# Two small weight loads issued one turn earlier on the sync engine's queue in an eight-core graph network kernel

## The chip, the cores and the metric

The kernel runs on the 8 cores of one Trainium2 chip. Each core runs the same program and computes the first half of the network for all 64 batches; its own 8 batches stand first in its copy of the input. The metric is device time in microseconds (us) of the slowest core.

## The reference

`x` is 64 batches of 128 nodes with 128 features, and `adj` one 128x128 adjacency matrix for all. Four layers follow one another, each with a residual sum and a layer norm:

```python
x = layernorm(x + attention(x, W, adj))               # 4 heads, masked softmax
x = layernorm(x + gcn3(x, W[3], adj, bias))           # adj's diagonal, upper and lower part
x = layernorm(x + mlp_bn(x, adj, W1, g1, W2, g2))     # A_hat x, W1, batch norm, relu, W2, batch norm
x = layernorm(x + gcn_lstm(x, adj, Wg, Wih, Whh))     # two graph layers, four short LSTMs
```

The batch norms run over all 64 x 128 tokens, which is why every core computes the first stages for all batches.

## The kernel before, in words

The first block (span about 0 to 276 us) treats the 64 batches in 16 groups of 4. For a group, TensorE (PE) computes `queries`, `keys` and `values` from `xt_in`, the transposed input. Products of fp32 precision are made of a high and a low part: ACT rounds the high part (`q_high`, `k_high`), DVE or POOL subtracts it to get the low one (`k_low`, `q_low`). DMAs then move these parts into per-head layouts, `q_pairs` and `k_head`: `lay_queries` (line 525) issues 2 moves of 128 KB, `lay_keys` (line 513) 4 moves, of 64 KB without and 128 KB with both parts. For each batch, `scores` on PE, `max` on DVE, `exp` on ACT, `transpose`, `probs_high`, `probs_low`, `attend` and `attention_out` follow. Then for the group: `first_sum` on POOL (line 1119) adds `xg`, the input in natural layout; statistics and norm make `x1`; PE runs `aggregate` (line 594, with `adj3_hi` and `adj3_lo`), `mix` (with `w_l1`), `neighbours` and `hidden` (with `w1t_hi` and `w1t_lo`).

The order on each engine is written out by hand in tables, `FILL_*` for the first five groups (lines 373 to 441), `TURN_*` for the loop and `DRAIN_*` for the end. An engine works strictly in its order and waits on semaphores. `keep_clock` (line 92) are idle matmuls of PE at fixed places.

Two such orders matter here:

- POOL: `xt_high(3)`, `late_split`, `first_sum(0)`, `xt_low(3)`, `x1_rstd(0)`, `x1_apply(0)`, ... (lines 434 and 435). `late_split` (line 1175) makes `adj3_hi`, `adj3_lo`, `w1t_hi` and `w1t_lo` in four instructions (lines 1178, 1179, 1181, 1183). Ahead of them it waits for both loads of the semaphore `mlp1_loaded`. `xt_high(3)` and `xt_low(3)` (lines 1190, 1193) split the input of group 3.
- PE: `transpose(6)`, `keys(3)`, `scores(8)`, `queries(3)`, `attend(5)`, `transpose(7)`, ... (lines 378 and 379). `keys(3)` waits for `xt_low(3)`. `scores(8)` is the first batch of group 2 and waits until all head moves of group 2 have landed (line 686 and 687). `k_high(3)` on ACT waits for the same.

SP issues most of the DMAs, in the order of its program (lines 533 to 580). It starts with the first loads, and then `turn(t)` runs for t.c = -1, 0, 1, ... In turn c it issues the moves of group c + 1, each behind a wait for the part that it moves, then the load of `xt_in` for group c + 3, once `values(c + 1)` is done. Turn -1 has the moves of group 0 (half of those are issued by ACT). Turn 0 has the moves of group 1, and behind them:

```python
for g in range(2):
    sp.dma_start(xg[:, g, :], io["x"][:, g * T:(g + 1) * T]).then_inc(xg_ld[g], 16)
for tile, name in ((w1t, "w1t"), (bn1p, "bn1p")):
    sp.dma_start(tile[:], io[name]).then_inc(mlp1_loaded, 16)
sp.dma_start(w_l1[:], io["w_l1"]).then_inc(w_l1_loaded, 16)
```

`w1t` is 128 rows of 1 KB, `bn1p` 128 rows of 24 bytes (bias, gain and offset of the first batch norm). Of `bn1p` nothing is read before `hidden_out` (line 811), at 80 us; `late_split` waits for it because it shares the semaphore. Turn 1 has the moves of group 2.

The later blocks (the two batch norms and the second MLP product, 276 to 308 us; the last graph layers and LSTMs on the core's own batches, to the end) are not touched.

Of the kernel before, what the change touches and what calls it, by code (L numbers as in the profile page):

```python
# [50 lines left out]
def ds(start, size):  # L51
    return bass.ds(start, size)


def need(eng, sem, value):

    if isinstance(value, int) and value <= 0:
        return
    eng.wait_ge(sem, value)
# [19 lines left out]
def turns(body, first, last, count=G):  # L79
    for c in range(first, last):  # L80
        body(Turn(c, count))


def build(nc, io):
    with ExitStack() as ctx:
        def sb(name, shape, dt=F32, side=None, scope=ctx):
            return scope.enter_context(nc.sbuf_tensor(name, shape, dt, side=side))
# [17 lines left out]
        w1t = sb("w1t", [D, HID * 128], side="right", scope=early)  # L105
# [5 lines left out]
        bn1p = sb("bn1p", [128, 3, HID])  # L111
# [80 lines left out]
        def v_heads(par, part):  # L192
# [14 lines left out]
        adj_loaded, wqkv_loaded, rows_loaded, w_l1_loaded, mlp1_loaded, rest_loaded = map(sem, (  # L207
            "adj_loaded", "wqkv_loaded", "rows_loaded", "w_l1_loaded", "mlp1_loaded", "rest_loaded"))
# [7 lines left out]
        def set_up_sync(sp):  # L216
            sp.dma_start(xt_in[:, 0, :], io["xt"][:, 0:T]).then_inc(xt_ld[0], 16)
            sp.dma_start(adjt[:], io["adjt"]).then_inc(adj_loaded, 16)
            sp.dma_start(adj[:], io["adj"]).then_inc(adj_loaded, 16)
            sp.dma_start(rows[:], io["rows"]).then_inc(rows_loaded, 16)  # L220
# [292 lines left out]
        def lay_keys(eng, par, both):  # L513

            for h in range(HEADS):
                src = slice(HD * h, HD * (h + 1))
                if both:
                    move(eng, k_laid, k_head[src, par, :, :, h, :].rearrange("p a b n -> p (a b) n"),
                         k_parts[src].rearrange("p a (b n) -> p (a b) n", n=N))
                else:  # L520
                    to = (HD * h + HALF) % D
                    move(eng, k_laid, k_head[to:to + HD, par, 0, :, h, :],
                         k_parts[src, 0].rearrange("p (b n) -> p b n", n=N))

        def lay_queries(eng, par, part):

            for pair in range(HEADS // 2):
                src = slice(HALF * pair, HALF * (pair + 1))
                to = (HALF * (pair + part)) % D
                move(eng, q_laid, q_pairs[to:to + HALF, par, pair, :], q_parts[src, part])  # L530

        with nc.Block() as block:
            @block.sync
            def _(sp):
                set_up_sync(sp)
                sp.dma_start(xt_in[:, 1, :], io["xt"][:, T:2 * T]).then_inc(xt_ld[1], 16)

                def load_xt(par, group):
                    sp.dma_start(xt_in[:, par, :], io["xt"][:, ds(group * T, T)]).then_inc(xt_ld[par], 16)

                def load_xg(par, group):
                    sp.dma_start(xg[:, par, :], io["x"][:, ds(group * T, T)]).then_inc(xg_ld[par], 16)

                def turn(t):
                    if t.has(P):
                        group, par = t.group(P), t.par(P)
                        if group == 0:
                            sp.wait_ge(bufs_set, BUFS_SET)
                        else:
                            sp.wait_ge(next_bufs_set, 1)  # L550

                        need(sp, score_mm, (group - 1) * GB)
                        need(sp, q_hi_done, group + 1)
                        lay_queries(sp, par, 0)
                        if group:
                            need(sp, k_hi_done, group + 1)
                            lay_keys(sp, par, both=False)
                            need(sp, q_lo_done, group + 1)
                            lay_queries(sp, par, 1)
                        need(sp, k_lo_done, group + 1)  # L560
                        lay_keys(sp, par, both=True)
                        if group + 2 < G:
                            need(sp, v_mm, group + 1)
                            load_xt(par, group + 2)
                    if t.has(L) and (t.c - L + 2 < G):
                        need(sp, s0_done, t.group(L) + 1)
                        load_xg(t.par(L), t.group(L) + 2)
                    if t.c == 0:

                        for g in range(2):  # L570
                            sp.dma_start(xg[:, g, :], io["x"][:, g * T:(g + 1) * T]).then_inc(xg_ld[g], 16)
                        for tile, name in ((w1t, "w1t"), (bn1p, "bn1p")):
                            sp.dma_start(tile[:], io[name]).then_inc(mlp1_loaded, 16)
                        sp.dma_start(w_l1[:], io["w_l1"]).then_inc(w_l1_loaded, 16)
                    if t.c == 1:

                        for tile, name in ((w2t, "w2t"), (bn2p, "bn2p"), (wg, "wg"), (lstm_b, "lstm_b")):
                            sp.dma_start(tile[:], io[name]).then_inc(rest_loaded, 16)

                turns(turn, -1, G + 1)  # L580

            @block.tensor
# [1222 lines left out]
```

## Time and profile before

| | |
|---|---|
| median of 3 runs | 379.51 us (375.77 to 404.17) |
| profiled execution, its own time | 379.15 us |
| its span on the slowest core, core 6 | 377.4 us |
| spans of cores 0 to 7 | 376.0, 373.6, 375.8, 371.6, 375.4, 369.8, 377.4, 376.6 us |
| mean granted TensorE clock, cores 0 to 7 | 0.989, 0.991, 0.990, 0.998, 0.990, 0.995, 0.986, 0.990 |
| busy on core 6: PE, DVE, ACT, POOL | 93%, 78%, 80%, 58% of the span |

The span runs from the first to the last instruction of a core; the execution's own time has 1.75 us around it. Times in the timelines are us from the span's start. The granted clock is a share of 2.4 GHz. "Idle before" is the engine's idle time ahead of an instruction, with what ended it; "issue" there means that the profile shows no releaser, and the true one has to be looked for in the waits of the code. A DMA's landing is counted from its issue.

### The profile page before, as it was taken

Reading aid. Unit: us, or ns where it says so; the run is one execution under the profiler, and the core shown is the slowest. Engines: PE = TensorE matmul, PEld = TensorE weight load, DVE = VectorE, ACT = ScalarE, POOL = GpSimd, SP = SyncE. Lnnn points to the kernel's source line nnn. Section 1 sums busy time; section 2 is a strip of 40 time slices with the busy share of each in tenths; the row PEclk is TensorE's granted clock in tenths of the full one; section 3 lists DMA queues with packets and bytes.
Section 4 is the critical chain, followed back from the end, with each engine's and each line's share of the span. In section 5 each row is a group of like instructions: output and inputs, shape, how many; then the busy total and the mean of one; then the engine's idle time right before and its main releaser. Section 6 shows DMA issues by size and latency. Waiting matters only on the chain. (4 is left out here: it accounts for less than half of the span.)

```text
span 377.4 us, 9488 instructions; the slowest of 8 cores (369.8 to 377.4 us)
## 1 busy us (share of the span) xinstructions
PE 350.4 (93%) x2812; PEld 295.6 (78%) x2818; DVE 295.7 (78%) x1422; ACT 301.9 (80%) x758; POOL 218.4 (58%) x348
## 2 busy tenths in 40 slices
PE   8788798999999999999999999799879988999993
PEld 3566578899999999999999989789734436879992
DVE  7487588989999999999999999886745446357665
ACT  2387488989999999999999999796859834577772
POOL 5236597888978988889888778789500004000002
PEclk9999699999999999999999999999999999999998
DMA  3879675354635735636556335100033000000001
GB/s 92 193 138 215 127 172 117 87 124 103 149 89 132 179 77 136 140 101 154 118 107 161 95 88 131 40 0 3 1 97 127 0 0 2 0 3 1 2 0 56
DMA packets 38276, 33.53 MB, mean 89 GB/s; under 512 B 4177, under 2 KB 29650, under 8 KB 38098
## 3 DMA queue, kind: packets, MB, share of 16 engines
q1 hardware_dynamic: 37346, 32.22, 36.2%
q10 hardware_dynamic: 880, 0.72, 0.8%
q8 instruction: 23, 0.38, 0.4%
q14 instruction: 27, 0.22, 0.3%
HBM read 11.43 MB, written 0.52 MB: 32 GB/s over the span
## 5 line engine op out<-in xcount | busy, mean ns | idle before, releaser
L829 ACT ACTIVATE work_a<-work_a 128x128 f32<-128x128 f32 x256 | 81.8, 403 | 1.7 <-DVE work_a L990 1.7
L990 DVE CUSTOM_DVE_ANT_0 work_a<-bank,mask 128x128 f32<-128x128 f32 x256 | 58.2, 287 | 6.8 <-issue 6.2
L618 PE MATMUL bank<-w_l,work_a 128*128 128x128 f32 x384 | 53.6, 278 | 0.0
L618 PEld LDWEIGHTS bank<-w_l,work_a 128*128 128x128 f32 x384 | 49.3, 191 | 1.2 <-ACT work_a L790 0.2
L692 PE MATMUL bank<-k_head,q_pairs 128*128 128x256 f32 x256 | 44.2, 297 | 5.0 <-issue 3.7
L784 ACT ACTIVATE probs_hi<-bank 128x512 f16<-128x512 f32 x64 | 38.5, 602 | 8.9 <-PE bank L627 8.8
L912 DVE SCALAR_TENSOR_TENSOR probs_lo<-bank,probs_hi 128x512 f16<-128x512 f32 x64 | 43.6, 682 | 1.1 <-ACT probs_hi L784 1.0
L692 PEld LDWEIGHTS bank<-k_head,q_pairs 128*128 128x128 f32 x256 | 36.1, 192 | 8.4 <-issue 6.0
L627 PE MATMUL bank<-ident,work_a 128*128 128x128 f32 x256 | 39.4, 277 | 2.6 <-DVE probs_lo L912 1.2
L627 PEld LDWEIGHTS bank<-ident,work_a 128*128 128x128 f32 x256 | 30.0, 141 | 7.0 <-ACT work_a L829 2.4
L790 ACT COPY work_a<-bank 128x384 f32<-128x384 f32 x64 | 30.6, 478 | 5.4 <-PE bank L591 4.6
L1082 POOL TENSOR_TENSOR work_a<-work_a,neg_half_wide 128x4 f32<-128x4 f32 (+1 forms) x34 | 33.2, 977 | 2.7
L1130 POOL TENSOR_TENSOR x_lo<-work_a,x_hi 128x256 fp32r<-128x256 f32 x32 | 23.4, 733 | 16.4 <-ACT x_hi L798 16.4
L641 PE MATMUL bank<-v_parts,probs_hi 128*128 128x68 bf16 x256 | 29.6, 194 | 1.4 <-DVE probs_lo L912 0.8
L900 DVE BATCH_NORM_STATS2 work_a<-work_a 128x6 f32<-128x128 f32 x128 | 27.9, 280 | 3.7 <-POOL work_a L1124 2.7
L1748 POOL TENSOR_TENSOR ln_ve<-ln_mv,eps_wide 128x4 f32<-128x4 f32 x2 | 0.4, 200 | 51.1 <-DVE ln_mv L1726 51.1
L1115 POOL TENSOR_SCALAR work_a<-work_a 128x128 f32<-128x128 f32 x64 | 27.8, 448 | 3.5 <-POOL work_a L1082 2.8
L644 PE MATMUL bank<-v_parts,probs_lo 128*128 128x68 bf16 x256 | 29.1, 192 | 0.0
L1296 PE MATMUL bank<-work_b,w2t 128*128 128x512 f32 x64 | 27.7, 594 | 1.2 <-ACT work_b L1278 1.2
L642 PE MATMUL bank<-v_parts,probs_hi 128*128 128x34 bf16 x256 | 28.6, 180 | 0.0
L1278 ACT ACTIVATE work_b<-wide,bn_fin 128x512 f32<-128x512 f32 x32 | 23.5, 803 | 5.5 <-DVE bn_fin L1228 4.0
L641 PEld LDWEIGHTS bank<-v_parts,probs_hi 128*128 128x128 f16 x256 | 23.3, 97 | 4.5 <-issue 2.3
(185 smaller groups left out, 1026.8 us busy)
## 6 DMA issues: line engine op xcount, KB each, us to landing
k_head<-k_parts SPq DMA_DIRECT2D x64, 128.0 KB, 2.7
q_pairs<-q_parts SPq DMA_DIRECT2D x62, 128.0 KB, 2.3
work_a<-in_xt SPq DMA_DIRECT2D x16, 256.0 KB, 4.2
work_a<-in_x SPq DMA_DIRECT2D x16, 256.0 KB, 3.9
k_head<-k_parts SPq DMA_DIRECT2D x60, 64.0 KB, 2.1
lstm_w<-in_lstm_w SPq DMA_DIRECT2D x1, 2048.0 KB, 9.9
out<-fin SPq DMA_DIRECT2D x2, 256.0 KB, 2.0
k_head<-k_parts ACTq DMA_DIRECT2D x4, 64.0 KB, 2.9
```

The costliest lines, as they stand in the source:

```text
L618: mm = pe.matmul(z_bank(y)[:, b * D:(b + 1) * D], agg3[:, b % 2, k * N:(k + 1) * N], w_l1[:, k, :], start=(k == 0), stop=(k == 2))
L627: mm = pe.transpose(PTB[:, h * N:(h + 1) * N], scores[:, b % 2, h * N:(h + 1) * N], ident[:])
L641: pe.matmul(both, high, first_parts, start=True, stop=False)
L642: pe.matmul(second, high, v_parts[:, group % 2, 2, vb, head], start=False, stop=False, skip_group_check=True)
L644: mm = pe.matmul(both, low, first_parts, start=False, stop=True)
L692: mm = pe.matmul((S0, S1)[b % 2][:, 2 * pair * N:2 * (pair + 1) * N], q_pairs[:, par, pair, slot * N:(slot + 1) * N], k_head[:, par, part, ...
L784: act.mul(probs_hi[:, b % 2, :], PTB[:], PROB_SCALE).then_inc(pt_hi, 1)
L790: act.copy(agg3[:, y % 2, :], y_bank(y)[:, 0:3 * N]).then_inc(y_out, 1)
L829: e = act.activation(scores[:, b % 2, cols], scores[:, b % 2, cols], ACT.Exp, bias=neg_max[:, b % 2, h:h + 1], scale=-1.0)
L912: dve.scalar_tensor_tensor(probs_lo[:, b % 2, :], PTB[:], PROB_SCALE, probs_hi[:, b % 2, :], ALU.mult, ALU.subtract).then_inc(pt_out, 1)
L990: op = dve.tensor_tensor_reduce(scores[:, b % 2, cols], (S0, S1)[b % 2][:, cols], mask[:], -1.0, 3.0e38, ALU.add, ALU.min, neg_max[:, b % ...
L1082: pool.tensor_tensor(ln_rs[:, i, at], ln_rs[:, i, at], neg_half[:, at], ALU.pow).then_inc(done, 1)
```

## The change

The loads of `w1t` and `bn1p` leave turn 0 and are issued in turn -1: behind the moves of group 0 and the load of `xt_in` for group 2, and ahead of the moves of group 1, the load of `xt_in` for group 3 and the two loads of `xg`. Nothing else is changed; the semaphore and its count stay.

```diff
@@ -565,12 +565,14 @@
                     if t.has(L) and (t.c - L + 2 < G):
                         need(sp, s0_done, t.group(L) + 1)
                         load_xg(t.par(L), t.group(L) + 2)
+                    if t.c == -1:
+
+                        for tile, name in ((w1t, "w1t"), (bn1p, "bn1p")):
+                            sp.dma_start(tile[:], io[name]).then_inc(mlp1_loaded, 16)
                     if t.c == 0:
 
                         for g in range(2):
                             sp.dma_start(xg[:, g, :], io["x"][:, g * T:(g + 1) * T]).then_inc(xg_ld[g], 16)
-                        for tile, name in ((w1t, "w1t"), (bn1p, "bn1p")):
-                            sp.dma_start(tile[:], io[name]).then_inc(mlp1_loaded, 16)
                         sp.dma_start(w_l1[:], io["w_l1"]).then_inc(w_l1_loaded, 16)
                     if t.c == 1:
```

## Rows read from the trace of the kernel before

**Rows 1.** Spans and mean granted TensorE clock of two of the eight cores

```profile
core 3: 371.6 us, clock 0.998
...
core 6: 377.4 us, clock 0.986
```

**Rows 2.** PE's timeline, core 6: start, duration, line, operation, [idle before <- releaser]

```profile
36.35 0.64 PE L627 MATMUL bank<-ident,work_a 128*128 128x128 f32 x4
39.21 0.76 PE L591 MATMUL bank<-xt_hi,wqk_hi 128*128 128x512 f32 x1 [2.22 <-issue]
...
41.95 1.19 PE L692 MATMUL bank<-k_head,q_pairs 128*128 128x256 f32 x4 [1.11 <-issue]
...
48.04 0.42 PE L591 MATMUL bank<-adj_hi,x_hi 128*128 128x384 f32 x1
```

**Rows 3.** PE's timeline, core 3, the same stretch

```profile
36.82 0.47 PE L591 MATMUL bank<-xt_hi,wqk_hi 128*128 128x512 f32 x1 [0.68 <-issue]
...
38.41 0.71 PE L692 MATMUL bank<-k_head,q_pairs 128*128 128x256 f32 x4 [0.65 <-issue]
...
42.68 0.42 PE L591 MATMUL bank<-adj_hi,x_hi 128*128 128x384 f32 x1
```

**Rows 4.** PE's timeline, core 1, the same stretch

```profile
37.09 0.47 PE L591 MATMUL bank<-xt_hi,wqk_hi 128*128 128x512 f32 x1 [0.99 <-issue]
...
38.67 0.81 PE L692 MATMUL bank<-k_head,q_pairs 128*128 128x256 f32 x4 [0.65 <-issue]
```

**Rows 5.** POOL's timeline, core 6

```profile
30.70 0.61 POOL L1190 CAST xt_hi<-work_a 128x512 fp32r<-128x512 f32 x1 [0.51 <-DMA work_a<-in_xt]
34.05 0.51 POOL L1178 CAST adj_hi<-adj_split_t 128x384 fp32r<-128x384 f32 x1 [2.73 <-DMA bn1p<-in_bn1p]
...
36.62 1.27 POOL L1124 TENSOR_TENSOR work_a<-work_a 128x512 f32<-128x512 f32 x1
37.84 1.27 POOL L1193 TENSOR_TENSOR xt_lo<-work_a,xt_hi 128x512 fp32r<-128x512 f32 x1
```

**Rows 6.** SP's DMA issues in order of time, core 6

```profile
13.09 0.97 SPq L539 DMA_DIRECT2D work_a<-in_xt  x1
16.39 1.15 SPq L511 DMA_DIRECT2D q_pairs<-q_parts  x2
...
26.85 0.43 SPq L573 DMA_DIRECT2D w1t<-in_w1t  x1
27.33 0.43 SPq L573 DMA_DIRECT2D bn1p<-in_bn1p  x1
...
28.35 1.16 SPq L511 DMA_DIRECT2D q_pairs<-q_parts  x2
...
33.48 2.64 SPq L511 DMA_DIRECT2D k_head<-k_parts  x4
```

**Rows 7.** DVE's timeline, core 6

```profile
31.93 0.69 DVE L1051 TENSOR_TENSOR k_parts<-bank,k_parts 128x512 fp32r<-128x512 f32 x1
...
34.38 0.29 DVE L937 TENSOR_TENSOR work_a<-bank,work_a 128x128 f32<-128x128 f32 x1
```

**Rows 8.** DMAs issued 21.45 to 25.2, 23 to 28.2, 33.45 to 36.2: median us to landing

```profile
k_head<-k_parts SPq DMA_DIRECT2D x4, 128.0 KB, 3.1
...
w1t<-in_w1t SPq DMA_DIRECT2D x1, 128.0 KB, 5.5
bn1p<-in_bn1p SPq DMA_DIRECT2D x1, 3.0 KB, 6.7
...
k_head<-k_parts SPq DMA_DIRECT2D x4, 128.0 KB, 4.6
```

**Rows 9.** Core 6: busy PE, PEld, DVE, ACT, POOL; granted clock, DMA share, GB/s

```profile
16.00:17.00 1.00, 0.82 (x7) 0.85 (x8) 0.00 (x0) 1.00 (x3) 0.04 (x1) 1.00 0.29 102
...
34.00:36.00 2.00, 1.72 (x24) 1.51 (x23) 2.00 (x17) 1.47 (x5) 1.87 (x4) 1.00 1.16 228
...
40.00:42.00 2.00, 0.89 (x3) 0.19 (x2) 1.08 (x4) 0.07 (x1) 1.82 (x4) 0.50 0.83 219
```

## The prediction

> **What bounds the kernel now.** I read the cores first, because the time is that of the slowest of eight. Core 6 ends at 377.4 us, core 3 at 371.6 us [rows 1]. The reader should ask where these 5.8 us arise. The timeline of PE answers: the first aggregation (the matmul on adj_hi) starts at 48.04 us on core 6 [rows 2] and at 42.68 us on core 3 [rows 3]. From there to the end core 6 takes 377.4 - 48.04 = 329.4 us, core 3 371.6 - 42.68 = 328.9 us. So nearly the whole difference, 5.4 of 5.8 us, is there by the first aggregation, and what is lost or won in the first 48 us is carried to the end one for one. The change lies in that stretch, and so all that counts is how much earlier the first aggregation starts.
>
> What does PE wait for there? On core 6 it ends the transpose of batch 6 at 36.35 + 0.64 = 36.99 us, stands idle 2.22 us until `keys(3)` at 39.21 us, and then 1.11 us until `scores(8)` at 41.95 us [rows 2]. Two different things end these waits.
>
> The first is POOL. `keys(3)` needs `xt_low(3)`, which POOL runs from 37.84 to 39.11 us [rows 5]. Ahead of it POOL had stood 2.73 us, until 34.05 us, with `bn1p` as the releaser of its first instruction of `late_split` [rows 5]. That is the load which the change moves.
>
> The second is a transfer. `scores(8)` is the first of group 2 and waits until all head moves of group 2 have landed. SP issues the last four of them from 33.48 to 36.12 us [rows 6], and their median landing is 4.6 us behind the issue [rows 8]. The DMA engines are then full: share 1.16 at 228 GB/s from 34 to 36 us, where two overlapping transfers of one engine can count twice [rows 9]. PE starts `scores(8)` only at 41.95 us, though `keys(3)` had ended at 41.95 - 1.11 = 40.84 us [rows 2]. So I take the landing at about 41.9 us.
>
> A third thing lies in the same rows: the TensorE clock. From 40 to 42 us it is granted 0.50, that is 1.2 GHz instead of 2.4 [rows 9]. On core 3, which idled 0.68 + 0.65 = 1.33 us around `keys(3)`, the four matmuls of `scores(8)` take 0.71 us [rows 3]; on core 6, which idled 2.22 + 1.11 = 3.33 us, 1.19 us [rows 2]. Core 1 idled 0.99 + 0.65 = 1.64 us and was already at 0.81 us [rows 4].
>
> **The change part by part.**
>
> *Two issues at the new place.* SP has ended the load of `xt` for group 2 at 13.09 + 0.97 = 14.06 us and issues nothing before the q moves of group 1 at 16.39 us: 2.33 us free [rows 6]. `w1t` and `bn1p` took 0.43 us each, about 0.96 us with the gaps [rows 6], and would be done at 15.0 us. If each took as long as the load just ahead of it, 0.97 us, they would end at 16.0 us. Either way nothing behind them on SP (the 12 moves of group 1 and the load of `xt` for group 3) is issued later. Cost on SP: 0, and at most a few tenths.
>
> *Their transfer at the new place.* They stand in SP's queue behind all moves of group 0, so they can't pass those. The engines are at a share of 0.29 from 16 to 17 us [rows 9], 0.7 us of free time. The last four moves of group 1 land 3.1 us behind their issue [rows 8], so the queue is short by then and a delay from 16 us has been worked off. Value 0; from below I allow nothing, from above the whole transfer, 1.68 us (next part but one), which is the rival on the slow side.
>
> *POOL.* `late_split` no longer waits. Its first instruction follows `xt_high(3)`, which ends at 30.70 + 0.61 = 31.31 us, so 2.74 us earlier. Its four instructions fill 36.62 - 34.05 = 2.57 us [rows 5] and end at 33.88 us. Next on POOL is `first_sum(0)`, which needs `attention_out(3)`; DVE ends that at 34.38 + 0.29 = 34.67 us [rows 7]. So the wait doesn't vanish: 0.8 us of it comes back as a wait for DVE. `first_sum(0)` starts at 34.7 instead of 36.62 us, `xt_low(3)` ends 1.9 us earlier, at 37.2 us, and `keys(3)` starts at 37.3 us. It takes 0.94 us at full clock (38.41 - 0.65 - 36.82 on core 3 [rows 3]) and ends at 38.3 us.
>
> *The head moves of group 2.* This is what is late next, and it decides the gain. SP's issue: with two issues less ahead, SP can start the q moves of group 2 at 27.4 instead of 28.35 us [rows 6]. The last four moves also need `k_low(2)`, which DVE ends at 31.93 + 0.69 = 32.62 us [rows 7], so they can start at 32.7 instead of 33.48 us: 0.8 us earlier at most, and nothing on a core where ACT's or DVE's results release the moves already. The DMA engines: the two loads no longer stand ahead of the moves in a full queue. From below, by bytes alone, 134 KB at 228 GB/s is 0.59 us [rows 8, 9]. From above, `w1t` landed at 26.85 + 5.5 = 32.35 us and `bn1p` at 27.33 + 6.7 = 34.03 us, so 1.68 us passed between these two landings [rows 6, 8]. With the 0.8 us of SP's side near it, I take 0.9 us, nearer to the lower row: other transfers (`x`, `w_l1`) shared the 1.68 us.
>
> One rule of the Trainium skill is to be held against the value by bytes. The row: `bn1p`, 3.0 KB in 128 rows of 24 bytes, lands 1.2 us further behind its issue than `w1t` with 128 KB [rows 8]. "DMA: Bandwidth & Descriptors", section Bandwidth, says that transfers under 64 KB are ruled by their descriptors, and shows 0.68 us for 4 KB. By bytes the two free 0.59 us, by that page, as an estimate, 0.59 + 0.68 = 1.27 us; the time would be 378.6 or 377.9 us.
>
> *PE.* `scores(8)` then starts at 41.0 us. PE's idle time around `keys(3)` is 0.3 + (41.0 - 38.3) = 3.0 us, against 3.33 us before. Core 1 had half of that and its clock fell [rows 4], so on core 6 I leave the clock low, and the 48.04 - 41.95 = 6.09 us from `scores(8)` to the first aggregation unchanged.
>
> *What else comes earlier.* The loads of `x` and `w_l1` and the later loads move ahead by up to 0.9 us; nobody waits for them now, 0. DVE's statistics of group 0 start 1.9 us earlier, and end in a wait for `scores(8)`, 0.
>
> **The sum.** 0.9 us of 48.04, carried one for one. The profiled execution took 379.15 us, 1.75 us of it around the span of 377.4. 379.15 - 0.9 = 378.25, so 378.2 us. The median of the runs shown is 379.51 us, 0.36 us above the profiled one, with runs from 375.77 us: the forecast lies inside what the unchanged kernel does. The other cores gain as much or less, and core 6 stays the slowest.
>
> **The rivals.**
>
> *The clock holds.* If the landing on the slowest core comes early enough, PE idles no more than core 3 did (1.33 us, held), against 1.64 us on core 1 (fell) [rows 3, 4]. The price is the stretch from `scores(8)` to the first aggregation: 6.09 us on core 6, 42.68 - 38.41 = 4.27 us on core 3 [rows 2, 3], so 1.8 us more: 376.4 us. For it: several cores are near that bound, and cores differ in one execution by more than it asks. Against it: on core 6 the landing would have to be at about 39.6 us, 2.3 us earlier.
>
> *Hidden anyway.* The head moves land when they did, because results release them and other transfers fill the queue. POOL's and PE's waits change names only: keys earlier by 1.9 us, the wait for the landing longer by as much. 379.15 us. For it: the landing already ends PE's last wait before. Against it: 134 KB do leave a full queue.
>
> *Slower.* The early loads delay the head moves of group 0 or 1, and with them `scores(0)` at 16 us or `scores(4)` at 27 us, from which all attention hangs. The price is the transfer of the two loads, 0.9 us by the value taken, 1.68 us at most, while the gain at 42 us is eaten by the same shift: 379.15 + 0.9 = 380.05 us. It decides from the point where the loads take more than the free 0.7 us from 16 to 17 us plus the slack of group 1. For it: DMA is full right ahead of that gap. Against it: PE's and ACT's wait for group 0 ends at 16 us, and the two loads are queued behind these moves and a load of 256 KB. The Trainium skill has the rule for this rival: "DMA: Bandwidth & Descriptors", section Issuing engines are not separate DMA queues, says that DMAs of SP and ACT interleave on the same 16 engines, so ACT's moves of group 0 could be slowed by SP's loads; by it the time would be those 380.05 us, but the gap that follows in the trace speaks for little of it.
>
> *Much faster.* All cores go as core 3: 371.6 + 1.75 - 0.9 = 372.4 us or below. It needs both the clock and an early landing everywhere.
>
> **How the numbers follow.** Forecast (0.9 us from the landing, clock as before) 0.44; clock holds 0.20; hidden anyway 0.19; slower 0.14; much faster 0.03. The forecast's own range, with 0.59 to 1.68 us, is 377.5 to 378.6 us; with the runs' own scatter (375.77 and 379.51 us of one kernel) and the rivals at 376.4 and 380.05 us the range is 374.8 to 380.4 us. 2% is 7.6 us, about what a measurement of this kernel can tell from no change. Faster by that would be below 371.9 us, only a part of the last case: 0.03. Slower by it has no case, 0.02 for what I don't see. Within: 0.95.
>
> **What would show it.** Right: in SP's timeline the two issues stand between 14 and 16.4 us and the moves of group 1 still start at the end of `q_high(1)`; POOL's first instruction of `late_split` follows `xt_high(3)` with no idle time and a new short wait, for DVE, stands ahead of `first_sum(0)`; PE's wait ahead of `keys(3)` is some 0.3 us, and the one ahead of `scores(8)` has grown to 2 to 3 us. Span less the start of the first aggregation is still 328 to 330 us. Wrong: `scores(0)` or `scores(4)` later than before (the slow rival); `scores(8)` at the same distance behind the transpose of batch 6 as before (hidden); or its four matmuls at 0.71 us on every core (the clock held).

## The result and the profile after

The changed kernel takes 376.72 us (median of 20 runs, 374.96 to 379.58), the kernel before beside it 378.64 us (20 runs, 375.77 to 415.81). The ratio is 0.9953, 95% interval 0.9936 to 0.9970: 1.8 us faster, certain in its sign and far inside 2%. Timed once more (`c0_change_again`), it gave 0.9959, 0.9936 to 0.9981. A few executions of every kernel (2 of the 20 before) fell in a slower state of the chip, up to 416 us; the medians and ranges count them, the ratios and their intervals do not, so a ratio need not be the quotient of two medians. The profiled execution took 376.87 us, with a span of 375.1 us on core 0; before it was 379.15 and 377.4 us. Lines of the changed kernel from 568 on stand two or more further down than before (591 is 593, 692 is 694, 1178 is 1180).

The cores, spans and granted clock; core 6 was the slowest before:

```profile
core 0: 375.1 us, clock 0.988
...
core 6: 371.1 us, clock 0.990
```

The answer to [rows 1]: core 6 lost 6.3 us, but core 0 is now the slowest, and it lost only 0.9 us of its 376.0. So one core's gain and the metric tell different things, and neither core stands for the metric: in the 31 executions of the changed kernel behind the two ratios the slowest was core 2 ten times, core 0 eight times and core 6 never, and in the 34 of the kernel before that were timed beside `c0_change_again` it was core 6 three times. In those 34 and the 11 of the changed kernel beside them the slowest core's span fell from 377.05 to 375.08 us in the mean, 2.0 us, and the mean of all cores from 373.93 to 372.61 us, 1.3 us. What follows reads one execution of each. First the engine from which a wait was taken, POOL's timeline on core 6 (start, duration, line, operation, idle before and its releaser):

```profile
30.80 0.61 POOL L1192 CAST xt_hi<-work_a 128x512 fp32r<-128x512 f32 x1
31.35 0.51 POOL L1180 CAST adj_hi<-adj_split_t 128x384 fp32r<-128x384 f32 x1
...
34.76 1.27 POOL L1126 TENSOR_TENSOR work_a<-work_a 128x512 f32<-128x512 f32 x1 [0.78 <-DVE work_a L939]
35.98 1.28 POOL L1195 TENSOR_TENSOR xt_lo<-work_a,xt_hi 128x512 fp32r<-128x512 f32 x1
```

Against [rows 5], the 2.73 us of idle time ahead of `adj_hi` are gone, and 0.78 us has come back as a wait for DVE ahead of `first_sum(0)`. `xt_low(3)` ends at 37.26 us instead of 39.11. The releaser is the row that answers to [rows 7], DVE's timeline on core 6:

```profile
31.94 0.69 DVE L1053 TENSOR_TENSOR k_parts<-bank,k_parts 128x512 fp32r<-128x512 f32 x1
...
34.39 0.29 DVE L939 TENSOR_TENSOR work_a<-bank,work_a 128x128 f32<-128x128 f32 x1
```

Both are at the places that they had before (31.93 and 34.38 us). SP's issues on core 6 answer to [rows 6]:

```profile
12.62 0.89 SPq L539 DMA_DIRECT2D work_a<-in_xt  x1
13.56 0.94 SPq L571 DMA_DIRECT2D w1t<-in_w1t  x1
14.54 0.47 SPq L571 DMA_DIRECT2D bn1p<-in_bn1p  x1
16.18 1.16 SPq L511 DMA_DIRECT2D q_pairs<-q_parts  x2
...
27.50 1.15 SPq L511 DMA_DIRECT2D q_pairs<-q_parts  x2
...
32.85 2.75 SPq L511 DMA_DIRECT2D k_head<-k_parts  x4
```

The two loads lie in the gap ahead of group 1's moves, with 1.17 us to spare; group 1's moves start at 16.18 us (before 16.39). Group 2's start 0.85 us earlier and the last four 0.63 us. Their landing, first core 6, then core 0, for the issues from 33 to 35.6 us (median us to landing in the last column):

```profile
k_head<-k_parts SPq DMA_DIRECT2D x4, 128.0 KB, 3.3
```

```profile
k_head<-k_parts SPq DMA_DIRECT2D x2, 128.0 KB, 5.6
```

On core 6 the 4.6 us of [rows 8] have become 3.3; on core 0 the last two moves take 5.6. PE shows what that means. Core 6, then core 0:

```profile
37.36 0.47 PE L593 MATMUL bank<-xt_hi,wqk_hi 128*128 128x512 f32 x1 [0.35 <-issue]
...
38.49 0.71 PE L694 MATMUL bank<-k_head,q_pairs 128*128 128x256 f32 x4 [0.19 <-issue]
...
42.85 0.41 PE L593 MATMUL bank<-adj_hi,x_hi 128*128 128x384 f32 x1
```

```profile
36.23 0.47 PE L593 MATMUL bank<-xt_hi,wqk_hi 128*128 128x512 f32 x1 [0.35 <-issue]
...
40.01 1.20 PE L694 MATMUL bank<-k_head,q_pairs 128*128 128x256 f32 x4 [2.84 <-issue]
...
46.64 0.42 PE L593 MATMUL bank<-adj_hi,x_hi 128*128 128x384 f32 x1
```

Read against [rows 2]. On core 6 the two waits of 2.22 and 1.11 us are now 0.35 and 0.19, the four matmuls of `scores(8)` take 0.71 us, and from `scores(8)` to the first aggregation pass 42.85 - 38.49 = 4.36 us instead of 6.09. Core 0 has only exchanged one long wait for another: 0.35 us ahead of `keys(3)`, 2.84 us ahead of `scores(8)`. Its clock fell, and the same stretch takes 46.64 - 40.01 = 6.63 us. The windows of both show the granted clock (third column from the right), the answer to [rows 9]. Core 6:

```profile
16.00:17.00 1.00, 0.65 (x3) 0.68 (x4) 0.00 (x0) 1.00 (x3) 0.25 (x1) 0.50 0.50 85
34.00:36.00 2.00, 1.72 (x24) 1.51 (x23) 2.00 (x17) 1.46 (x5) 1.24 (x2) 1.00 1.02 218
...
40.00:42.00 2.00, 2.00 (x27) 2.00 (x23) 1.77 (x15) 2.00 (x6) 1.52 (x5) 1.00 0.62 149
```

Core 0:

```profile
38.00:40.00 2.00, 0.00 (x0) 0.02 (x1) 0.26 (x1) 0.00 (x1) 1.75 (x4) 0.62 1.05 237
40.00:42.00 2.00, 1.99 (x7) 1.67 (x7) 0.75 (x8) 1.10 (x2) 0.00 (x0) 0.50 0.26 69
42.00:44.00 2.00, 2.00 (x20) 1.71 (x19) 0.96 (x5) 1.09 (x2) 0.61 (x1) 0.50 0.00 0
```

Core 0's DMA engines are full from 38 to 40 us (share 1.05 at 237 GB/s) while PE stands still, and empty from 42 us on: PE waits for the backlog. The first row of core 6 is a side matter: its clock is at 0.50 there, 1.00 before. At `scores(0)`, from 16 to 20 us, it fell on four cores before (0, 2, 4, 7) and on three after (3, 4, 6), and `scores(4)` starts on core 6 where it did. Over all eight cores, before and after, from the same rows of PE:

| | `keys(3)` idle | `scores(8)`, latest (mean) | first aggregation, latest (mean) |
|---|---|---|---|
| before | 0.68 to 2.23 us | 41.95 (39.7) | 48.04 (45.2) |
| after | 0.34 to 0.35 us | 40.01 (38.1) | 46.64 (42.8) |

Around 40 us the clock held on two cores before (3 and 5) and on seven after, all but core 0. In this pair of profiles the mean core gained 2.4 us at the first aggregation and the latest 1.4 us; the slowest span is 2.3 us shorter.

### The profile page after: what moved, and what is told of

Same layout as the page of the kernel before. It is cut to its first block and busy times, and to the rows that moved or that the text cites. A ratio compares the mean times of both kernels' runs of the same rounds, so it can differ in the third digit from the quotient of the medians.

```text
span 375.1 us, 9488 instructions; the slowest of 8 cores (369.0 to 375.1 us)
## 1 busy us (share of the span) xinstructions
PE 349.7 (93%) x2812; PEld 295.8 (79%) x2818; DVE 295.5 (79%) x1422; ACT 302.1 (81%) x758; POOL 218.9 (58%) x348
## 5 line engine op out<-in xcount | busy, mean ns | idle before, releaser
L914 DVE SCALAR_TENSOR_TENSOR probs_lo<-bank,probs_hi 128x512 f16<-128x512 f32 x64 | 43.6, 681 | 1.1 <-ACT probs_hi L786 1.1
```

Of the source, the lines that this page charges most:

```text
L914: dve.scalar_tensor_tensor(probs_lo[:, b % 2, :], PTB[:], PROB_SCALE, probs_hi[:, b % 2, :], ALU.mult, ALU.subtract).then_inc(pt_out, 1)
```

## The experiments

The theory after the result: the gain is the emptied queue ahead of group 2's head moves, and POOL's wait is only its companion. The rivals: it is POOL's wait; it is the clock alone. "Lag" below is the start of `scores(8)` less the end of SP's last `k_head` issue of group 2. Where PE comes to `scores(8)` without idle time, as on five cores of the change, the moves had landed before, and the lag is only an upper bound of their landing.

| kernel | loads out of the queue | POOL free | median us | beside before | ratio, 95% interval |
|---|---|---|---|---|---|
| change, again | yes | yes | 376.86 | 378.63 | 0.9959, 0.9936 to 0.9981 |
| e1, POOL waits | yes | no | 378.35 | 378.63 | 0.9978, 0.9949 to 1.0007 |
| e2, split later | no | moved | 379.26 | 378.63 | 1.0017, 0.9995 to 1.0040 |
| e2b, split in two | no | yes | 378.77 | 379.03 | 0.9995, 0.9974 to 1.0016 |
| e3, clock kept | no | no | 378.67 | 379.03 | 1.0011, 0.9986 to 1.0036 |
| e5, fewer loads | yes, and more | yes | 376.71 | 378.63 | 0.9954, 0.9927 to 0.9982 |
| e7, rest in turn 6 | yes | yes | 377.30 | 379.03 | 0.9960, 0.9940 to 0.9981 |
| e8, e5 and e7 | yes, and more | yes | 377.37 | 379.03 | 0.9948, 0.9923 to 0.9973 |
| g1, loads behind | yes | yes | 377.42 | 378.90 | 0.9942, 0.9916 to 0.9968 |
| d1, more loads | no, more in it | yes | 380.09 | 378.90 | 1.0019, 0.9993 to 1.0045 |
| d2, `w_l1` too | yes, and more | yes | 377.34 | 378.90 | 0.9941, 0.9916 to 0.9967 |
| e4, clock kept | yes | yes | 378.26 | 378.90 | 0.9972, 0.9941 to 1.0004 |

**The change again.** No edit.

> The changed kernel once more, as the yardstick for the others on the same chip. Both theories: 0.995 of the kernel before, about 1.9 us less. In its trace keys(3) starts 0.3 us behind the transpose of batch 6, and the cores differ in when scores(8) starts and in whether the granted clock stays at 2.4 GHz around 40 us.

Measured: 0.9959. The picture is the same, down to the core: core 0 is the slowest (376.6 us), its lag 5.2 us against 2.5 to 3.4 on the others, and its first aggregation starts at 47.51 us, 7.04 us behind `scores(8)`. That it is core 0 both times is chance as far as the executions show (eight of 31, see above).

**POOL's wait put back alone.** `w_l1` is issued last of turn 0, so waiting for it makes POOL wait as before while the two loads stay early.

```diff
                         pool.wait_ge(mlp1_loaded, 32)
+                        pool.wait_ge(w_l1_loaded, 16)
```

> The two loads stay at their early place, but late_split on POOL also waits for the load of w_l1, which is still issued in turn 0, so POOL's wait comes back without any change to the DMA queue. Theory A (the gain is POOL's wait: keys(3) came 1.9 us earlier, so that PE idled less around it and kept its clock): POOL stands idle 1 to 2.5 us ahead of line 1180 again, PE idles 1 to 2 us ahead of keys(3), the clock falls on most cores, and the time is within 0.5 us of the kernel before. Theory B (the gain is the transfer: the loads left a full queue, so the head moves of group 2 land earlier): scores(8) starts as early as in the changed kernel and the gain of 1.9 us stays.

Measured: 0.9978, between the change and no change. POOL's timeline, core 0:

```profile
33.43 0.51 POOL L1181 CAST adj_hi<-adj_split_t 128x384 fp32r<-128x384 f32 x1 [2.38 <-DMA w_l<-in_w_l]
```

and what PE makes of it there:

```profile
38.60 0.47 PE L593 MATMUL bank<-xt_hi,wqk_hi 128*128 128x512 f32 x1 [1.93 <-issue]
```

`keys(3)` waited 0.94 to 1.99 us on five cores, on three about 0.35, where `w_l1` had landed early enough. The lag kept its gain (3.4 us in the mean; 4.2 before), and on no core did `scores(8)` wait behind `keys(3)`: the moves were there, and POOL's wait was the last one. The clock fell on cores 0 and 1. So POOL's wait is worth something once the queue is emptied, about half of the gain by the middle of the interval; the interval reaches from the whole gain to none.

**POOL's wait taken away in the kernel before.** Twice. First by moving the whole split behind `x1_apply(0)`:

```diff
-            ("late_split", 0), ("first_sum", 0), ("xt_low", 3), ("x1_rstd", 0), ("x1_apply", 0), ...
+            ("first_sum", 0), ("xt_low", 3), ("x1_rstd", 0), ("x1_apply", 0), ("late_split", 0), ...
```

> The loads as in the kernel before, in turn 0; on POOL late_split moves behind x1_apply(0), where POOL has idle time and the loads have landed. So POOL's wait ahead of xt_low(3) goes without any change to the queue. Theory A: keys(3) follows the transpose of batch 6 within 0.5 us and the gain is the full 1.9 us. Theory B: the head moves land as before, the wait moves to scores(8), and the time is that of the kernel before within 0.4 us.

Measured: 1.0017. This one doesn't decide: the split now stood right ahead of the aggregation that needs it, and from `scores(8)` to the first aggregation passed 5.2 to 6.7 us on every core. So the split was cut in two instead, the part without the loads at the old place, the part with them, and the wait, ahead of `x2_rstd(0)`, where the loads have long landed:

```diff
-            ("late_split", 0), ("first_sum", 0), ...
+            ("adj_parts", 0), ("first_sum", 0), ...
-            ..., ("x1_low_1", 1), ("x2_rstd", 0), ...
+            ..., ("x1_low_1", 1), ("w1t_parts", 0), ("x2_rstd", 0), ...
```

On PE the first aggregation then waits for the two adjacency parts alone, and `hidden(0)` for all four.

> The loads as in the kernel before. On POOL the two instructions that make adj3_hi and adj3_lo stand at late_split's place without a wait, since they need no load; those for w1t, with the wait, go to an idle stretch of POOL at 65 us, ahead of x2_rstd(0), and hidden(0) waits for them. So POOL's wait goes without any change to the queue and, other than in e2_split_later, without late work on POOL. Theory A (POOL's wait): the full gain, 1.5 to 2.3 us less than before. Theory B (the transfer): keys(3) comes early but scores(8) doesn't; 0 to 0.5 us less. If both were needed, something between, 0.8 to 1.2 us.

Measured: 0.9995. `keys(3)` waited 0.34 to 0.36 us on all eight cores, as in the change, and the time is that of before. PE's timeline, core 5 of this kernel, says why:

```profile
36.33 0.47 PE L591 MATMUL bank<-xt_hi,wqk_hi 128*128 128x512 f32 x1 [0.35 <-issue]
...
40.38 1.19 PE L694 MATMUL bank<-k_head,q_pairs 128*128 128x256 f32 x4 [3.12 <-issue]
...
47.09 0.42 PE L591 MATMUL bank<-adj_hi,x_hi 128*128 128x384 f32 x1
```

The wait has only changed its name. Cores 4, 5 and 6 have lags of 4.9, 5.5 and 4.4 us, and aggregate first at 47.27, 47.09 and 45.46 us; the rest start by 44.2. The theory that POOL's wait was the whole cause falls: taken away alone it brings nothing, taken away beside the emptied queue about half of the gain (e1).

**The queue emptied without early loads.** e2b, with `w1t` and `bn1p` issued at the end of turn 1, behind group 2's head moves: nothing goes early, but the queue ahead of the moves is emptied as in the change.

```diff
                     if t.c == 0:
 ...
-                        for tile, name in ((w1t, "w1t"), (bn1p, "bn1p")):
-                            sp.dma_start(tile[:], io[name]).then_inc(mlp1_loaded, 16)
 ...
+                    if t.c == 1:
+
+                        for tile, name in ((w1t, "w1t"), (bn1p, "bn1p")):
+                            sp.dma_start(tile[:], io[name]).then_inc(mlp1_loaded, 16)
```

> The kernel before with w1t and bn1p issued last of all in turn 1, so behind the head moves of group 2, and with POOL's split of w1t, and its wait, ahead of x2_rstd(0); the aggregation waits only for the split of the adjacency. The queue ahead of the head moves of group 2 is emptied of 128 KB as in the change, and POOL doesn't wait, but nothing is issued early. If the gain is the emptied queue (with POOL's wait gone beside it): lag from the last k_head issue of group 2 to scores(8) 3.3 us in the mean of the cores instead of 4.2, first aggregation 42 to 44 us on most cores, time 376.5 to 377.3, ratio 0.994 to 0.997. If it took the early issue itself (the head moves of groups 0 and 1 in another order on the queue): as e2b, ratio 1.000, 378.5 to 379.2. The rival that the loads cost groups 0 and 1 something in the change would show here as a time below the change's, 376.0 or less.

Measured: 0.9942, the whole gain of the change. Against e2b only the place of the two loads differs, and the intervals (0.9916 to 0.9968, 0.9974 to 1.0016) are apart. The lag is 2.4 to 3.0 us on all cores, the first aggregation 41.4 to 43.9 us. The early issue is no part of the gain; the emptied queue is. It has two sides. On the DMA engines the last four moves land 2.9 us behind their issue instead of 3.5 (medians, mean of the cores). On SP the issue of the last one ends 1.5 us ahead of the end of `transpose(6)` instead of 1.3 us (mean of the cores). A cost of the early issue doesn't show either: the interval overlaps the change's.

**Other loads in their place.** The change, with the next four loads moved ahead of group 2's moves:

```diff
-                    if t.c == 1:
-
                         for tile, name in ((w2t, "w2t"), (bn2p, "bn2p"), (wg, "wg"), (lstm_b, "lstm_b")):
```

> The changed kernel with the loads of w2t, bn2p, wg and lstm_b moved from turn 1 to turn 0, so from behind the head moves of group 2 to ahead of them: the suspected cost put back, with other data, and larger. POOL's late_split still waits for nothing. If what stands on the queue ahead of group 2's moves sets scores(8): lag 4.5 us or more in the mean, scores(8) at 39 us or later on most cores, clock fallen there again, ratio 1.000 or above against the kernel before (378.6 to 381). If POOL's wait was the cause of the gain: ratio 0.995 to 0.996 as in the change.

Measured: 1.0019, the gain gone, though POOL doesn't wait for the loads and `keys(3)` waits only 0.34 to 0.35 us. SP's issues and PE's timeline, core 5:

```profile
26.10 0.43 SPq L576 DMA_DIRECT2D w_l<-in_w_l  x1
26.57 0.43 SPq L578 DMA_DIRECT2D w2t<-in_w2t  x1
27.05 0.43 SPq L578 DMA_DIRECT2D bn2p<-in_bn2p  x1
27.52 0.43 SPq L578 DMA_DIRECT2D wg<-in_wg  x1
27.99 0.43 SPq L578 DMA_DIRECT2D lstm_b<-in_lstm_b  x1
28.53 1.14 SPq L511 DMA_DIRECT2D q_pairs<-q_parts  x2
```

```profile
36.58 0.47 PE L591 MATMUL bank<-xt_hi,wqk_hi 128*128 128x512 f32 x1 [0.35 <-issue]
...
41.18 0.77 PE L692 MATMUL bank<-k_head,q_pairs 128*128 128x256 f32 x4 [3.67 <-issue]
```

The four loads are issued ahead of group 2's moves, which start at 28.53 us here and at 26.17 on core 5 of the change. The expected mean lag of 4.5 us was wrong, it is 2.96, and the moves land 2.9 us behind their issue, as in g1. The cost lies on SP: the last `k_head` issue ends 0.2 us ahead of the end of `transpose(6)` in the mean of the cores, in the change 1.7, and `scores(8)` started 2.0 to 4.9 us behind the last transpose on six cores, where in g1 it was 1.1 to 1.3 on all. So loads ahead of the moves cost the whole gain here, and mainly by SP's side; that they slow the transfer too, g1 against e2b shows and this kernel does not.

**More loads taken out.** e5 is the change with the loads of `xg` for group 1 and `w_l1` issued in turn 1 behind group 2's moves; d2 is the change with `w_l1` in turn -1 too.

```diff
+                    if t.c == 1:
+                        sp.dma_start(xg[:, 1, :], io["x"][:, T:2 * T]).then_inc(xg_ld[1], 16)
+                        sp.dma_start(w_l1[:], io["w_l1"]).then_inc(w_l1_loaded, 16)
                     if t.has(L) and (t.c - L + 2 < G):
 ...
-                        for g in range(2):
-                            sp.dma_start(xg[:, g, :], io["x"][:, g * T:(g + 1) * T]).then_inc(xg_ld[g], 16)
-                        sp.dma_start(w_l1[:], io["w_l1"]).then_inc(w_l1_loaded, 16)
+                        sp.dma_start(xg[:, 0, :], io["x"][:, 0:T]).then_inc(xg_ld[0], 16)
```

> On top of the change, the load of x for group 1 (256 KB) and of w_l1 (192 KB) go behind the head moves of group 2; nobody reads them before 50 us. SP has two more issues less ahead of the moves of group 2 and the queue 448 KB less. Theory B: by the rows of before, 448 KB at 228 GB/s are 2 us, of which SP's and DVE's side let through about 1 us, so 1 us more than the change, and the slowest core gains most. Theory A: keys(3) is where it was, and the gain over the change is 0 to 0.4 us.

```diff
                         for tile, name in ((w1t, "w1t"), (bn1p, "bn1p")):
                             sp.dma_start(tile[:], io[name]).then_inc(mlp1_loaded, 16)
+                        sp.dma_start(w_l1[:], io["w_l1"]).then_inc(w_l1_loaded, 16)
```

> The changed kernel with w_l1 issued right behind bn1p in turn -1 as well: one more load out of the queue ahead of group 2's head moves, and onto the one ahead of group 1's. If the emptied queue pays: lag of group 2 under 3.3 us, time 376.0 to 376.9, ratio 0.993 to 0.995. The rival that loads early on delay the head moves of group 1: scores(4) later than 27.4 us on most cores, keys(3) and all behind it later by as much, ratio 0.998 or more. If the slowest core's gain is used up already: 376.7 to 377.1.

Measured: 0.9954 and 0.9941, neither to be told from the change. And yet both have the first aggregation at 43.6 us or earlier on every core, 3.0 us ahead of the change's slowest. The first matmuls of `scores(12)`, the first batch of group 3, show where this goes, on core 4 of e5:

```profile
52.73 1.16 PE L695 MATMUL bank<-k_head,q_pairs 128*128 128x256 f32 x4 [1.55 <-issue]
```

and on core 5 of g1:

```profile
54.70 1.19 PE L696 MATMUL bank<-k_head,q_pairs 128*128 128x256 f32 x4 [3.45 <-issue]
```

Group 3's moves are late next. In d2, where nothing was put in front of them, core 0 waits 0.63 us at the same place. On the first two cores the span less the start of the first aggregation is 332.9 us, not 328 to 330, and in g1 the second aggregation starts 18.5 us behind the first on core 5, 13.8 us on core 0: the gain at the first aggregation is lost again at the next late moves. (Core 0 of d2 has 332.1 us, but some 2 us of it belong to the last section.) That this wait is all that keeps the gain from the time is not shown; on cores 0 to 4 of g1 and on core 6 of e5 it is not there.

**The later loads out of the way of group 3.** `w2t`, `bn2p`, `wg` and `lstm_b` in turn 6, upon the change (e7) and upon e5 (e8).

```diff
-                    if t.c == 1:
+                    if t.c == 6:

                         for tile, name in ((w2t, "w2t"), (bn2p, "bn2p"), (wg, "wg"), (lstm_b, "lstm_b")):
```

> On top of the change, the loads of w2t, bn2p, wg and lstm_b (274 KB, read only behind 276 us) go from turn 1, where they stand ahead of the head moves of group 3, to turn 6. If what a load costs is its place in the queue ahead of the next group's head moves, then scores(12) at 51 us, which waits 0.2 us at most in the changed kernel, has nothing left to win: 0 to 0.3 us less than the change. If the queue is full beyond 41 us and this is carried on, 1 us less.

> The kernel of e5_fewer_loads_ahead with the loads of w2t, bn2p, wg and lstm_b in turn 6. In e5 the wait that went at scores(8) stood again at scores(12), up to 1.55 us, behind 448 KB more in the queue of group 3. If that is why e5 won nothing over the change, the wait at scores(12) goes here and the time is 1 us less than the change. If e5 won nothing because the landing of group 2 doesn't count, the time is that of the change.

Measured: 0.9960 and 0.9948, no gain to be told from the change's. In e8's profile the first aggregations are early again, and the slowest core (2, 377.1 us) loses its time from 90 to 200 us, a stretch in which these edits add only four loads, at 114 us: its aggregations start 0.8 us behind those of core 4 at 89 us and 4.7 us at 202 us. PE's timeline on core 2 shows the greater part of it:

```profile
100.14 0.72 PE L695 MATMUL bank<-k_head,q_pairs 128*128 128x256 f32 x4 [1.39 <-issue]
...
176.81 0.71 PE L695 MATMUL bank<-k_head,q_pairs 128*128 128x256 f32 x4 [1.33 <-issue]
```

Both are the first batch of a later group, and at the first of them SP had ended the last issue of the group's moves at 97.15 us and DVE stood idle too: the same wait as at `scores(8)`, 2.7 of some 4 us. Core 4 has none of over 0.5 us in that stretch. So late moves strike one core or another in later groups too, and an edit at group 2 takes away only one of the chances. Why the moves are late there stays open.

**The clock alone.** Filler matmuls keep PE busy in the two waits, upon the kernel before (e3) and upon the change (e4):

```diff
-                      ("transpose", 3): (YB, 5), ("transpose", 5): (YB, 5)}
+                      ("transpose", 3): (YB, 5), ("transpose", 5): (YB, 5), ("keys", 3): (YB, 5), ("scores", 8): (YB, 4)}
```

> The kernel before with 5 idle matmuls ahead of keys(3) and 4 ahead of scores(8), at the places where PE stands idle; nothing else. The clock is then kept at 2.4 GHz on most cores around 40 us. Theory A with the clock as the price: scores(8) comes no earlier, but the stretch from there to the first aggregation takes 4.3 instead of 5.8 us on the slow cores, and the time is 1 to 1.5 us less than before, most of what the change brought. Theory B: the clock is no part of it, 0 to 0.3 us less.

> The changed kernel with filler matmuls on TensorE ahead of keys(3) (5) and of scores(8) (4), as in e3 upon the kernel before. On the cores whose group 2 moves land late (core 0 in the two profiles of the change: 6.6 and 7.0 us from scores(8) to the first aggregation) the stretch should be 4.3 us. If the fallen clock on this one core still costs the span what its stretch shows: 2 us less on it, time 375.0 to 376.0, ratio 0.990 to 0.993. If, as in e3, what is kept there is lost behind it: 376.5 to 377.3, ratio 0.995 to 0.997.

Measured: 1.0011 and 0.9972. PE's timeline, core 7 of e3:

```profile
41.57 0.71 PE L692 MATMUL bank<-k_head,q_pairs 128*128 128x256 f32 x4 [0.89 <-issue]
...
45.85 0.42 PE L591 MATMUL bank<-adj_hi,x_hi 128*128 128x384 f32 x1
```

The clock was kept on all eight cores (4.27 to 4.40 us for the stretch), and the latest first aggregation came 2.2 us earlier (45.86 us on core 6), and the time did not move. Span less first aggregation is 329.0 to 333.6 us there: core 2 gives back 4 us behind, 1.1 of them in the last block. Over the executions behind the ratio the mean granted clock of all cores is 0.9920 against 0.9892 before, and the mean span 374.5 against 374.4 us. But the fillers take time themselves: `scores(8)` starts at 40.5 us in the mean of the cores, 39.7 before. In e4 the fillers cost what they keep: `scores(8)` starts 2.3 us behind the last transpose on every core, where the change has 1.1 to 1.5 us on six of them. So keeping the clock at the price of fillers buys nothing; what the clock would give back without them, these two kernels do not show.

## Why the prediction was right and where it was wrong

It gave 378.2 us against a profiled 379.15, a gain of 0.9 us. Measured were 376.72 us and a gain of 1.8 us by the ratio. The sign and the range hold. The term for group 2's head moves was mis-sized, the clock was left low where on most cores it held, and the claim about the cores was wrong. That a sum over one core of one profile came so near is in part luck: single executions of the changed kernel scatter by more than the gain (374.96 to 379.58 us).

*SP's issues at the new place: 0.* Right. `w1t` took 0.94 us, the upper of the two values weighed, `bn1p` 0.47 us, and on core 6 group 1's moves start no later.

*Their transfer: hidden.* Right. On core 6 `scores(0)` starts at 16.35 us (before 16.18), `scores(4)` at 27.25 us (before 27.24). Core 0 starts `scores(0)` at 15.33 us (before 16.19). The slow rival's price never appeared; with another 192 KB early (d2) `scores(4)` starts 0.3 us later in the mean of the cores (27.15 against 26.86 us), and the time shows nothing of it. The Trainium skill, "DMA: Bandwidth & Descriptors", section Issuing engines are not separate DMA queues, says that the DMAs of SP and ACT interleave on the same 16 engines; that ACT's half of group 0 suffers from it is not borne out by these rows.

*POOL: 2.73 us gone, 0.8 us back as a wait for DVE, keys(3) at 37.3 us.* Right on core 6: 0.78 us, and 37.36 us. By e2b this alone moves nothing, as the sum had it; what the sum left out is that it is worth about half of the gain once the moves are early (e1, by the middle of a wide interval).

*The head moves of group 2: 0.9 us, between 0.59 and 1.68.* The mechanism was right, as g1 against e2b and d1 against the change show. The size was too small: the latest `scores(8)` went from 41.95 to 40.01 us, 1.9 us, above the upper bound (1.5 us in the second profile of the change); in the mean of the cores it is 1.6 us (1.0). I had bounded the queue side and SP's side apart and taken one value for both. They add: on core 6 the last issue ends 0.5 us earlier, and the landing is 1.3 us quicker in the median behind it. In the mean of the eight cores the median landing of the last four moves is 3.7 us before, 3.3 and 3.2 us in the two profiles of the change, so 0.4 to 0.5 us quicker; what else came at `scores(8)` is SP's side and, where PE ran into it without idle time, POOL's. By bytes the term was 0.59 us. The Trainium skill's rule for small transfers ("DMA: Bandwidth & Descriptors", section Bandwidth), whose table was taken with DMAs issued by GpSimd, gave 1.27 us as an estimate and the nearer time, 377.9; but the landings in the mean lie nearer to the value by bytes, and no kernel took out `bn1p` alone, so whether its 3 KB cost more than their bytes was not shown.

*The clock: low on the slowest core, 6.09 us unchanged.* Half right. On the slowest core of the two profiles it fell, and its stretch grew, to 6.63 and 7.04 us. On the other seven it held: the rival "clock holds" describes them. For it I had asked for a landing at 39.6 us on core 6; `scores(8)` started at 38.49. Over the executions timed beside each other the slowest core's mean granted clock was 0.9860 before and 0.9895 in the change, a difference of 1.3 us of its span (an estimate: 0.35% of 377 us). How much of the gain that is stays open, as e3 had the same rise (0.9842 to 0.9892) without a gain.

*Other cores gain as much or less, and core 6 stays the slowest.* Wrong. Core 7 gained 5.2 us at the first aggregation (46.75 to 41.51). They gained more because both waits went and the clock held. And core 6 was an accident of the profile: it is the slowest in three of 34 executions before and in none of 31 after. Over those 34 and the 11 of the change beside them the slowest core gained 2.0 us and the mean core 1.3, so the metric got more than the mean core, other than in this pair of profiles.

*Carried one for one.* Within 0.9 us on the slowest core (span less first aggregation 328.5 us; 329.4 before), and it is only a rule near this point: over the eight cores before it runs from 328.0 to 330.2 us, and e5 and g1 go up to 332.9.

*The sum.* The latest `scores(8)` 1.9 us earlier, the stretch behind it 0.5 us longer, the rest 0.9 us shorter: 377.4 - 2.3 = 375.1. That one profiled execution shows 0.5 us more than the runs' ratio is what one execution can scatter.

## What to carry to other kernels

When two waits end close together on one engine, the one that the profile names first may be worth nothing alone: here POOL's 2.7 us bought no time (e2b), 131 KB out of a full DMA queue bought about half of the gain with POOL's wait put back (e1, a wide interval) and all of it with that wait gone (g1). Ask of each load ahead of a critical transfer whether anyone reads it soon; if not, behind the transfer is as good a place as early. And on several cores the time is that of whichever is latest, and that changes from execution to execution: ask how a change moves the spread of the cores, not how it moves the core that one profile calls the slowest. Here core 6 lost 6.3 us between two profiles, and the time 1.8.

## What the hardware showed beyond that

In one execution of the change `scores(8)` starts 2.4 to 5.9 us behind SP's last issue for it, by core. In both profiles of the change it is core 0 that is late; in e2b cores 4 and 5; in g1 none. Core 0's landings are longer for other transfers too (`w_l1` 7.8 us, core 1 5.9, over the same 24 to 42 us). Why a core is late stays open; in e8 it was core 2, at two later groups.

The granted clock also fell in the last block, which no edit touches: from 340 to 350 us on core 0 of g1 (first line) but not on its core 6 (second), with PE as busy on both:

```profile
340.00:350.00 10.00, 10.00 (x59) 9.92 (x58) 6.56 (x24) 7.29 (x22) 0.00 (x0) 0.81 0.00 1
```

```profile
340.00:350.00 10.00, 9.89 (x70) 9.62 (x69) 7.32 (x29) 7.46 (x26) 0.00 (x0) 1.00 0.00 1
```

Between 330 and 360 us it was seen only on cores 0 to 3, on both of 0 and 1 or both of 2 and 3 or all four, in every profile but those of before, of the change's first and of e5. It costs such a core up to 2.2 us: from the first instruction of ACT behind the batch norm to the end pass 67.1 us on core 0 of g1 and 64.8 on its core 6. In the profiles of e1, e2, e3, e4, e7, e8, g1, d1 and d2 it lies on the core that sets the span. One profiled span of these kernels can therefore be 2 us off without any cause in the edit. What brings it on, no run here shows.
